# Linear attention in four sequences: the end of one sequence interleaved with the key features of the next

### Which function is being tuned?

```python
def _L1_attn_ref(x, w_qkv, proj_matrix, w_out, b_out):      # x is the layer norm of the residual
    ...
    _elu1 = lambda x: jnp.where(x > 0, x + 1.0, jnp.exp(x))
    qkv = x @ w_qkv
    q, k, v = jnp.split(qkv, 3, axis=-1)
    ...
    q_proj = _elu1(jnp.einsum('bhnd,hdf->bhnf', q, proj_matrix))
    k_proj = _elu1(jnp.einsum('bhnd,hdf->bhnf', k, proj_matrix))
    kv = jnp.einsum('bhnf,bhnd->bhfd', k_proj, v)
    attn = jnp.einsum('bhnf,bhfd->bhnd', q_proj, kv)
    k_sum = k_proj.sum(axis=2)
    z = 1.0 / (jnp.einsum('bhnf,bhf->bhn', q_proj, k_sum) + 1e-08)
    attn = attn * z[..., None]
    out = attn.transpose(0, 2, 1, 3).reshape(b, n, d)
    return out @ w_out + b_out
```

### What was edited?

The body of the loop now has three forms (first, middle, last sequence). In a middle or last one, the previous sequence's four attending units stand after key pairs 0, 2, 4 and 6, and its output tiles after pairs 5, 7, 8, 9 and 10. The sequence's own query and value projections, two at every second key pair, are made there too, also for the first sequence. The negative part of all key units is ACT's. The next norm's statistics come after key pair 3, its halves after pairs 7 and 9. After the loop the last sequence's attending and output stand alone. The core of the diff:

```diff
-        F_USES = UNITS + 2 * O_UNITS
-        T_AFTER = {K_PAIRS: 0, K_PAIRS + 3: 1}
-        KEYS_AFTER = {K_PAIRS + 1: 0, K_PAIRS + 2: 1, K_PAIRS + 4: 2, K_PAIRS + 5: 3}
+        FIRST_ITEMS, ITEMS = FEAT_PAIRS, FEAT_PAIRS + O_UNITS
+        K_AT, A_AT = (0, 2, 3, 5, 6, 8, 9, 11), (1, 4, 7, 10)
+
+        def item(b, p, first):
+            if first:
+                return p
+            return (b - 1) * ITEMS + (FIRST_ITEMS + (K_AT[p] if p < K_PAIRS else p + O_UNITS))
...
+        REST_AFTER = {0: 0, 2: 2, 4: 4, 6: 6}
+        ATTEND_AFTER = {0: 0, 2: 1, 4: 2, 6: 3}
+        REST_THEN = {0: 1, 2: 3, 4: 5, 6: 7}
+        OUT_AFTER = {5: (0, 1), 7: (2, 3), 8: (4, 5), 9: (6,), 10: (7,)}
+        out_bank = lambda t: t % 2 if t < BT - 2 else 1
         SUMS_AFTER = {K_PAIRS + 1: 0, K_PAIRS + 2: 1, K_PAIRS + 3: 2, K_PAIRS + 4: 3}
+        T_AFTER = {K_PAIRS + 1: 0, K_PAIRS + 3: 1}
+        STATISTICS_AT, NORM_AT = 3, (K_PAIRS - 1, K_PAIRS + 1)
+        KEYS_AFTER = {K_PAIRS + 3: 0, K_PAIRS + 4: 1, K_PAIRS + 5: 2, K_PAIRS + 6: 3}
         KV_AFTER = K_PAIRS + 6
...
-        on_act = lambda u: u % 2 == 0
+        K_UNITS_ = RT2 * K_PAIRS
+        on_act = lambda u: u < K_UNITS_ or u % 2 == 0
...
+        slot_of = lambda p, r, first: RT2 * ((p if first else K_AT[p] if p < K_PAIRS else p + O_UNITS) % 2) + r
+        attend_banks = lambda at: RT2 * (at % 2)
 
         def sequences(eng, body):
-            with eng.Fori(0, BATCH - 1) as b:
-                body(b, True)
-            body(BATCH - 1, False)
+            body(0, True, True)
+            with eng.Fori(1, BATCH - 1) as b:
+                body(b, False, True)
+            body(BATCH - 1, False, False)
...
         def _(dve):
...
-            def body(b, more):
-                for u in range(UNITS):
-                    if more and u == 2:
+            def body(b, first, more):
+                for p in range(FEAT_PAIRS):
+                    negative_part(b, RT2 * p + 1, first)
+                    for r in range(RT2):
+                        feature(b, RT2 * p + r, first)
+                    if not first and p in ATTEND_AFTER:
+                        o = ATTEND_AFTER[p]
+                        normalise(b - 1, o, attend_banks(A_AT[o]))
+                    if not first:
+                        for t in OUT_AFTER.get(p, ()):
+                            add_bias(b - 1, t)
+                    if more and p == STATISTICS_AT:
                         norm.statistics(dve, b + 1, 0)
-                    if more and u == RT2 * K_PAIRS - 4:
-                        dve.wait_ge(norm.rstd_ready, b + 2)
-                        layer_norm(b + 1, 0)
-                    if more and u == RT2 * K_PAIRS + 2:
-                        layer_norm(b + 1, 1)
-                    if u + 1 < UNITS:
-                        negative_part(b, u + 1)
-                    feature(b, u)
-                for o in range(O_UNITS):
-                    normalise(b, o)
-                for t in range(BT):
-                    add_bias(b, t)
+                    if more and p in NORM_AT:
+                        if p == NORM_AT[0]:
+                            dve.wait_ge(norm.rstd_ready, b + 2)
+                        layer_norm(b + 1, NORM_AT.index(p))
...
         def _(act):
...
+            def body(b, first, more):
                 for p in range(FEAT_PAIRS):
                     for r in range(RT2):
-                        exponential(b, RT2 * p + r)
+                        exponential(b, RT2 * p + r, first)
+                    if p in REST_AFTER:
+                        copy_rest(b, REST_AFTER[p])
+                    if not first and p in ATTEND_AFTER:
+                        o = ATTEND_AFTER[p]
+                        copy_z(b - 1, o, attend_banks(A_AT[o]))
+                    if p in REST_THEN:
+                        copy_rest(b, REST_THEN[p])
...
         def _(pe):
...
+            def body(b, first, more):
...
                 for p in range(FEAT_PAIRS):
-                    features(b, p)
+                    if p == K_PAIRS:
+                        for s in range(2):
+                            pe.wait_ge(slot_free[s], rest[s] + 2)
+                    features(b, p, first)
+                    for i in (REST_AFTER.get(p), REST_THEN.get(p)):
+                        if i is None:
+                            continue
+                        project(b, *REST[i], i % 2, used[i % 2])
+                        if i >= len(REST) - 2:
+                            rest[i % 2] = used[i % 2]
+                        used[i % 2] = used[i % 2] + 1
+                        if i == REST_AFTER.get(p) and not first:
+                            o = ATTEND_AFTER[p]
+                            if o == 0:
+                                pe.wait_ge(kv_ready, (b - 1) * 8 + 8)
+                            attend(b - 1, o, item_attended(b, o), attend_banks(A_AT[o]))
+                    if not first:
+                        for t in OUT_AFTER.get(p, ()):
+                            s = out_bank(t)
+                            project_out(b - 1, t, s, used[s])
+                            used[s] = used[s] + 1
...
-                pe.wait_ge(kv_ready, b * 8 + 8)
-                for o in range(O_UNITS):
-                    attend(b, o)
-                    if more:
-                        for i in (2 * o, 2 * o + 1):
-                            project(b + 1, *REST[i], i % 2, used[i % 2])
-                            used[i % 2] = used[i % 2] + 1
-                for t in range(BT):
-                    project_out(b, t, used[t % 2])
-                    used[t % 2] = used[t % 2] + 1
```

More of the change, by code:

```diff
@@ L1265, in linear_attention @@
         O_UNITS = HB * KC
-        F_USES = UNITS + 2 * O_UNITS
         PROJ = 12
         SUMS = PAIRS // 2
-        FIRST_USES = PROJ // 2
-        USES = (1 + 4 + BT // 2, 4 + 4 + BT // 2)
         T_USES = HB + 1
-        T_AFTER = {K_PAIRS: 0, K_PAIRS + 3: 1}
-        KEYS_AFTER = {K_PAIRS + 1: 0, K_PAIRS + 2: 1, K_PAIRS + 4: 2, K_PAIRS + 5: 3}
+        FIRST_ITEMS, ITEMS = FEAT_PAIRS, FEAT_PAIRS + O_UNITS
[4 more added lines that the diff above has]
+            return (b - 1) * ITEMS + (FIRST_ITEMS + (K_AT[p] if p < K_PAIRS else p + O_UNITS))
+        item_attended = lambda b, o: (b - 1) * ITEMS + (FIRST_ITEMS + A_AT[o])
+        item_last = lambda o: FIRST_ITEMS + (BATCH - 1) * ITEMS + o
+        KEY_USES = 2
+        FIRST_USES = (4 + 1, 4 + 4)
+        USES = (4 + 3 + 1, 4 + 5 + 4)
+        REST_AFTER = {0: 0, 2: 2, 4: 4, 6: 6}
[3 more added lines that the diff above has]
+        out_bank = lambda t: t % 2 if t < BT - 2 else 1
         SUMS_AFTER = {K_PAIRS + 1: 0, K_PAIRS + 2: 1, K_PAIRS + 3: 2, K_PAIRS + 4: 3}
+        T_AFTER = {K_PAIRS + 1: 0, K_PAIRS + 3: 1}
+        STATISTICS_AT, NORM_AT = 3, (K_PAIRS - 1, K_PAIRS + 1)
+        KEYS_AFTER = {K_PAIRS + 3: 0, K_PAIRS + 4: 1, K_PAIRS + 5: 2, K_PAIRS + 6: 3}
         KV_AFTER = K_PAIRS + 6
@@ L1283, in linear_attention @@
         REST = [(what, h, c) for h in range(HB) for what in ("q", "v") for c in range(KC)]
-        on_act = lambda u: u % 2 == 0
+        K_UNITS_ = RT2 * K_PAIRS
+        on_act = lambda u: u < K_UNITS_ or u % 2 == 0
+        NEG_DVE = (UNITS - K_UNITS_) // 2
+        NEG_ACT = UNITS - NEG_DVE
+        negatives = lambda b, u: b * NEG_ACT + (u + 1 if u < K_UNITS_ else K_UNITS_ + (u - K_UNITS_) // 2 + 1) if on_act(u) else b * NEG_DVE + ((u - K_UNITS_) // 2 + 1)
+        assert FIRST_ITEMS % 2 == 0 and ITEMS % 2 == 0
+        slot_of = lambda p, r, first: RT2 * ((p if first else K_AT[p] if p < K_PAIRS else p + O_UNITS) % 2) + r
+        attend_banks = lambda at: RT2 * (at % 2)
         def sequences(eng, body):
-            with eng.Fori(0, BATCH - 1) as b:
-                body(b, True)
-            body(BATCH - 1, False)
+            body(0, True, True)
+            with eng.Fori(1, BATCH - 1) as b:
+                body(b, False, True)
+            body(BATCH - 1, False, False)
         @block.vector
@@ L1298, in layer_norm, with negative_part @@
                 last.then_inc(xn_ready, 1)
-            def negative_part(b, u):
+            def negative_part(b, u, first):
                 if on_act(u):
@@ L1304, in negative_part, with feature @@
                 dve.wait_ge(exp_ready, b * UNITS + (u + 1))
-                nc.vector.tensor_scalar(negative[:, u % FS, :], psF[:, u % FS, :], 0.0, None, ALU.min).then_inc(neg_dve, 1)
-            def feature(b, u):
                 p, r = divmod(u, RT2)
+                nc.vector.tensor_scalar(negative[:, u % FS, :], psF[:, slot_of(p, r, first), :], 0.0, None, ALU.min).then_inc(neg_dve, 1)
+            def feature(b, u, first):
+                p, r = divmod(u, RT2)
+                slot = slot_of(p, r, first)
                 if p < K_PAIRS:
                     into = k_feat[:, p, :].rearrange("p (c r f) -> p c r f", c=KC, r=RT2)[:, :, r, :]
-                    source = psF[:, u % FS, :].rearrange("p (c f) -> p c f", c=KC)
```

(139 more changed lines are left out.)

1 line of the change is left out of this document (removed).

### Where does the old version spend its time?

The page is one execution under the profiler, slowest core; times in us unless marked ns, Lnnn a source line. Parts: engine busy times, 40 slices in busy tenths (PEclk is TensorE's granted clock), DMA queues, the critical chain, the costliest instruction groups (busy, mean ns, idle before and its releaser), DMA issues. The chain is left out here.

```text
span 3493.7 us, 110556 instructions
## 1 busy us (share of the span) xinstructions
PE 3145.2 (90%) x44402; PEld 1928.6 (55%) x44404; DVE 2439.7 (70%) x5254; ACT 2101.2 (60%) x3185; POOL 1075.2 (31%) x1362
## 2 busy tenths in 40 slices
PE   4796899999999999999999999999974997888869
PEld 1674555555655555655556565555542775544436
DVE  7412888888688788787887868788767214366665
ACT  2221578887588788667887858788751221254533
POOL 1532433333333333333333333333321533200014
PEclk7797999999999999999999999999986898998979
DMA  4333000000000000000000000000012333000001
GB/s 154 97 74 72 1 3 3 2 2 4 15 3 2 2 3 2 4 15 4 2 2 3 3 3 3 2 3 2 2 59 79 89 66 83 0 1 0 0 1 48
DMA packets 74529, 79.39 MB, mean 23 GB/s; under 512 B 14608, under 2 KB 69312, under 8 KB 74304
## 3 DMA queue, kind: packets, MB, share of 16 engines
q1 hardware_dynamic: 53696, 57.42, 5.1%
q0 software_dynamic: 12288, 17.05, 3.0%
q10 hardware_dynamic: 8384, 2.67, 0.3%
HBM read 51.68 MB, written 29.62 MB: 23 GB/s over the span
## 5 line engine op out<-in xcount | busy, mean ns | idle before, releaser
L1068 PE MATMUL at_logits<-at_k_hi,at_q_hi 128*128 128x512 f16 x2048 | 781.2, 381 | 28.7 <-issue 15.6
L939 ACT ACTIVATE at_p_full<-at_logits,at_nmax,at_iscale 128x1024 f32<-128x1024 f32 x512 | 617.1, 1205 | 302.0 <-DVE at_nmax L672 295.9
L1068 PE MATMUL at_logits<-at_k_lo,at_q_hi 128*128 128x512 f16 x2048 | 776.7, 379 | 0.0
L1068 PE MATMUL at_logits<-at_k_hi,at_q_lo 128*128 128x512 f16 x2048 | 776.5, 379 | 0.0
L879 POOL TENSOR_TENSOR at_q_lo<-at_q_full,at_q_hi 128x256 f16<-128x256 f32 x512 | 344.6, 673 | 1160.1 <-DVE at_q_hi L661 1155.7
L685 DVE SCALAR_TENSOR_TENSOR at_p_lo<-at_p_full,at_rsum,at_p_hi 128x1024 f16<-128x1024 f32 x512 | 656.8, 1283 | 9.0 <-ACT at_p_hi L945 6.6
L945 ACT ACTIVATE at_p_hi<-at_p_full,at_rsum 128x1024 f16<-128x1024 f32 x512 | 597.1, 1166 | 11.8 <-DVE at_rsum L680 11.8
L949 ACT COPY at_a<-at_mixed 128x512 f32 (+1 forms) x1024 | 544.2, 586 | 14.0 <-PE at_mixed L1084 14.0
L667 DVE TENSOR_REDUCE at_top<-at_logits 128x1 f32<-128x512 f32 x512 | 353.0, 689 | 212.3 <-PE at_logits L1068 176.6
L1080 PEld LDWEIGHTS at_mixed<-at_wp_hi,at_p_hi 64*128 64x128 f16 x8192 | 357.7, 95 | 235.3 <-ACT at_a L949 184.6
L1080 PE MATMUL at_mixed<-at_wp_hi,at_p_hi 64*128 64x64 f16 x8192 | 418.3, 191 | 14.8 <-ACT at_a L949 10.9
(11 more groups left out here) (273 smaller groups left out, 4284.0 us busy)
## 6 DMA issues: line engine op xcount, KB each, us to landing
moe_x_wdown<-in_W_down SPq DMA_DIRECT2D x16, 640.0 KB
rows_scratch<-moe_r_rows SPq DMA_DIRECT2D x2, 4224.0 KB, 15.3
moe_x_wup<-in_W_up SPq DMA_DIRECT2D x8, 682.0 KB, 4.9
moe_r_x<-in_x SPq DMA_DIRECT2D x8, 512.0 KB, 11.1
at_x<-x_scratch SPq DMA_DIRECT2D x4, 1024.0 KB, 5.4
x_scratch<-at_x SPq DMA_DIRECT2D x32, 128.0 KB, 1.7
moe_r_x<-x_scratch SPq DMA_DIRECT2D x8, 512.0 KB, 11.1
last_x_residual<-x_scratch SPq DMA_DIRECT2D x8, 512.0 KB, 9.4
```

The costliest lines, as they stand in the source:

```text
L939: nc.scalar.activation(p_full[:, slot % 2, :], psL[:, slot % 2, :], ACT.Exp, bias=nmax[:, slot:slot + 1], scale=iscale[:, 0:1], accum_out= ...
L1068: last = nc.tensor.matmul(psL[:, slot % 2, keys], left[:, slot, c, :], right[:, c, keys], start=k == 0, stop=k == 5)
```

### How fast was the old version?

| | before |
|---|---|
| time, median of 3 runs | 3494.1 us (3493.28 to 3495.19) |
| the profiled execution's own time | 3495.5 us |
| its span | 3493.7 us |
| mean granted clock of PE | 0.944 |
| PE busy | 3145.2 us (90%) |
| DVE busy | 2439.7 us (70%) |
| ACT busy | 2101.2 us (60%) |
| POOL busy | 1075.2 us (31%) |

### Faster or slower?

Change in run time: -0.67%.

| | before | after |
|---|---|---|
| time, median | 3494.64 us (4 runs, 3493.28 to 3497.55) | 3471.57 us (4 runs, 3469.84 to 3473.66) |
| the profiled execution's own time | 3495.5 us | 3471.8 us |
| its span | 3493.7 us | 3470.0 us |
| mean granted clock of PE | 0.944 | 0.949 |
| PE, DVE, ACT busy | 3145.2, 2439.7, 2101.2 us | 3137.9, 2419.4, 2114.3 us |

The ratio of after to before is 0.9933, 95% interval 0.9916 to 0.995: 23 us faster, where 42 were forecast. The time lies inside the forecast range (3433 to 3473), at its upper end.

A forecast was written before the change was run, and what follows sets the result against it. The merged key part was taken as bound by PE, DVE and ACT working in order and waiting on each other, 42 us. Three turns give 32 us, the start 11, sum 43: 3452 us, 3433 to 3473 in 8 of 10 cases.

The forecast's parts named there:

- two pairs and one unit at 9.5 us ... 42 us: Merged key part: two key pairs and one attending unit take 9.5 us, so 38, plus 4: 42 us.
- 38 us of steps and 4 of statistics and bias: Merged key part: 38 us from two key pairs and one unit at 9.5 us, 4 for statistics and bias.
- The forecast's sum for PE, 33 us: PE in the merged part: features 8.2, eight projections 14, attending 7.4, four output tiles 3.5: 33 us.
- Its sum for DVE, 34: DVE in the merged part: 16 features of 0.69, four reciprocals of 3.35, four products of 0.69, statistics 4.1, norm and bias 3.
- The turn becomes 75.5 instead of 86.3, three times: Loop turn for one sequence: 75.5 us instead of 86.3, three times, 32 us less.
- The query part gains four output tiles, 3.4, and loses as much at its end: Query part: 3.4 us more for output tiles, as much less where PE waited for copied sums: 33.5 us.
- 14 us move ... at a cost of 3: 11 less: Ahead of the first sequence: eight projections, 14 us, move into its key part at a cost of 3: 11 us less.
- The way to the other side: Merged part: 13.5 us per two pairs and one unit makes it 58, the time near 3500; slower by over 0.2%: chance 0.04.

The follow-up runs named there:

- the cheap operation: The changed kernel with the reciprocal of z replaced by a multiplication by 1.0 on DVE, output not normalised: 3445.17 us, ratio 0.9852 to the kernel before.

### Why the prediction held in direction and missed in size

The forecast was 3452 us (3433 to 3473), the measurement 3471.6: 23 us of gain where 42 were forecast. The main cause of the outcome is the one that was forecast: the attending and output of one sequence, which had stood alone, went into the key part of the next, in which PE had been busy 11 to 13 of 16 to 23 us. A merged part here is a key part with that work in it. Three times attending, output and key part shrank, from 154.6 us together to 128.1, and 10.9 us of that were lost again in the query parts behind them. With the first sequence's projections put back ahead of the loop the kernel took 3477.5 us against 3496.2 before, so the rest of the change gives 19 of the 23 us, and these projections the others. The negative parts on ACT gave nothing: shared with DVE again the changed kernel took 3473.7 us (ratio to the kernel before 0.9934, against 0.9933), and alone in the kernel before they cost 14 us. The merging by itself, without the other two parts of the change, was not run.

Point by point:

- **Merged part, "two pairs and one unit at 9.5 us ... 42 us": the length held, its terms only in part.** Forecast was that the part's two key pairs and one attending unit, four times over, are paced by the attending unit's banks, which come free only behind ACT's copy, DVE's reciprocal and the product. Measured 43.3, 43.5 and 41.2. The reason was shown: with the reciprocal's 3.35 us cut to 0.42 the three parts fell to 38.0, 38.0 and 36.5, and the kernel by 28 us, while the same cut in the kernel before gave 10 us, which the trace shows in the last attending alone. The division into 38 us of steps and 4 of statistics and bias was lucky: the last merged part has no statistics and took 41.2 us, 10.3 a step with the bias in it, and the other two, with statistics, were only 2.1 and 2.3 us longer. The forecast's sum for PE, 33 us, was too small: with the cheap operation PE is busy 35.3 us there at full clock (eight projections at 3.7 us for two are 14.8, where the sum has 14). Its sum for DVE, 34, came out at 32.0.
- **"The turn becomes 75.5 instead of 86.3, three times": the first failing step.** 86.3 was one turn read as all. The last key part before had no norm work and took 16.4 us, not 22.7, so the third merge had 47.9 us to take away from and not 53. Over the three merges the stretches before come to 154.6 us where the forecast used 159.3: 4.7 us of gain that was never there. Another 2.1 were lost in the merged parts, 128.1 against 126.
- **"The query part gains four output tiles, 3.4, and loses as much at its end": the second failing step, and the larger one.** The three query parts behind the merges became 10.9 us longer; 1 us was forecast. Four tiles cost PE 3.8 to 4.1 us of busy time. In the last query part nothing came back, for there PE still waits for the copied sums: from turning the sums to attending 5.0 us, 5.4 before. In the others the end was shorter as forecast (1.9 us from turning the sums to the next key features, where 5.2 had passed up to attending), but new waits took nearly all of it: PE stood 0.8 and 2.8 us before output tiles, the latter before tile 6, whose bank was freed by a bias that stood on DVE behind the norm's first half. PE's idle time in such a part fell only from 4.4 us to 3.9 and 4.0. With two tiles moved later a part took 32.6 us where it had taken 34.0 at the same clock of 1.00, 1.4 us less. The clock does not explain the sum: query parts at like clocks grew by 3.7 us (33.3 to 36.9, both at 0.91) and 3.3 us (30.7 at 0.97 to 34.0 at 1.00).
- **Ahead of the first sequence, "14 us move ... at a cost of 3: 11 less": mechanism right, the cost too small.** 14.2 us went, and the first key part grew by 4.9. With the projections put back the trace is 8.3 us longer up to the first merged part, and the time 5.9 us longer.
- **The way to the other side did not come.** It was that the reciprocal, ahead of features that PE waits for, makes a step of two pairs and one unit 13.5 us long and the kernel no faster than before; a step took 10.3 to 10.9 on average.

Together: of the 19 us that were forecast and did not come, 6.8 lie in the merges, 10 in the query parts and about 2 ahead of the first sequence and in its key part.

The Trainium skill, TensorE: Matmul & The Clock Gate, section Part 1 (The HAM clock gate), says that the gate has two levels, chosen by how busy PE has lately been. By that rule, filling PE's gaps should raise the clock of the key parts, and the trace agrees: 0.67 to 0.84 in the key parts before, and 0.96 in the merged ones, which also hold attending and output (0.92 to 0.95 before, with PE busy throughout). It agrees in the other direction too: with the negative parts alone moved to ACT in the kernel before, the last key part spread the same matmuls over 19.8 us instead of 16.4, and its clock was 0.62 instead of 0.84.

The Trainium skill, VectorE: DVE Perf Modes, section First, the fixed hardware budget, describes the reciprocal as an iterative divide inside DVE's pipeline, with a repeat count. The trace shows its length: 3.35 us for 128x512 where the product of the same size, which reads PSUM, takes 0.69 and a multiplication in SBUF 0.42.

What stays open: the clock differs from part to part and from kernel to kernel where the work is the same (merged parts at 0.89 to 1.00, query parts at 0.91 to 1.00), and moves single parts by up to 3 us. What brings it down in one turn and not in the next was not tried.

### What carries over to other kernels?

When a tail is folded into the next turn, sum each turn apart: the last one often lacks the work that filled the gap, and its own tail stays (35.9 us before, 36.3 after). A slow operation that was covered by another engine while it stood alone (here a reciprocal of 3.35 us) comes to set the pace once its banks are shared with the next stage's units (PE waits for the banks, the banks for the slow operation, and that for PE's last result), and is then the next thing to shorten. Where a filler's result is taken off by an engine whose queue holds a norm or a longer job ahead of it, PE stops at the filler. Putting two fillers further apart gave back half of such a wait here (1.4 of 2.8 us), because other work then waited for the same kind of job.

### What did the runs show that I had not expected?

The negative parts of all key units on ACT made the kernel before 14 us slower (3510.2 against 3496.2) though DVE had less to do: in the last key part ACT was busy 16.8 of 19.8 us, and a lower granted clock (0.62 there, 0.76 in the query part behind it) outlasted the key part.

And a PE wait of 2.82 us in the third query part of the changed kernel was followed by 10.6 us at a clock of 0.72, during which PE was busy throughout. The same instructions, behind an equal wait one turn earlier, took 7.8 us at 1.00; so here the wait and the clock behind it cost twice the wait's length. Such a stretch does not follow every wait: with the projections put back ahead of the loop both query parts have this wait of 2.82 us and take 34.0 and 34.1 us at 1.00, and with the negative parts shared again one takes 35.4 us at 0.95 and the other 34.2 at 1.00. So of six waits of this length, four were not followed by a lower clock. The two stretches, the later turn first:

```profile
3229.68:3240.30 10.62, 10.62 (x84) 8.01 (x85) 6.32 (x12) 3.39 (x5) 1.51 (x3) 0.72 0.00 0
...
3152.15:3159.95 7.80, 7.80 (x84) 5.95 (x84) 6.32 (x12) 3.40 (x5) 1.53 (x3) 1.00 0.01 2
```
